# Attention scores of a fused block as sixteen 32x32 array tiles instead of masked full-array products

### Which function is being tuned?

```python
q = einsum('bse,edh->bsdh', x, Wq) + bq          # EMB 1024, D 32, HEADS 32
k = einsum('bse,edh->bsdh', x, Wk) + bk          # 8 key heads
v = einsum('bse,edh->bsdh', x, Wv) + bv
k = repeat(k, 4, axis=-1); v = repeat(v, 4, axis=-1)
scores = einsum('bsdh,bseh->bsde', q, k) / sqrt(32)
out = einsum('bsde,bseh->bsdh', softmax(scores, -1), v)
...
h = h + attn(layernorm(h)); h = h + ffn(layernorm(h))   # ffn: W plus 16 scaled rank-16 updates
```

### Which lines change?

The masked query copy on GpSimd is gone. The DRAM round trip delivers another layout: 8 groups x 4 token pairs fill each 32 partitions, and along a partition lie two tokens of each of the four positions, queries and keys side by side. It is written by four DMAs instead of one and read by four instead of one, and VectorE writes its source in two operations instead of one. The scores are 32 products on 32x32 tiles, 128 columns each: row tile `i` reads partitions 32i to 32i+31, column tile `r` writes partitions 32r to 32r+31, and each row tile writes a PSUM bank of its own. For that the score area is half of each of four banks, in `T` and `HT` together, so the scores also wait until `HT` has been read.

```diff
@@ -154,19 +154,20 @@
         ident = cst[:, C_ID:C_ID + P]
         perm = cst[:, C_PERM:C_PERM + P]
         mask_v = cst[:, C_MV:C_MV + R]
-        mask_q = cst[:, C_MQ:C_MQ + R]
         mask_k = cst[:, C_MK:C_MK + S]
 
-        T = ctx.enter_context(nc.psum_tensor("T", [P, L], F32))
+        TH = ctx.enter_context(nc.psum_tensor("TH", [P, 2 * L], F32))
+        T, HT = TH[:, 0:L], TH[:, L:2 * L]
+        SC = TH[:, :].rearrange("p (i n) -> p i n", i=4)[:, :, 0:256]
         Q = ctx.enter_context(nc.psum_tensor("Q", [P, L], F32))
-        HT = ctx.enter_context(nc.psum_tensor("HT", [P, L], F32))
         F = ctx.enter_context(nc.psum_tensor("F", [P, L], F32))
 
         O = F[:, 0:B * R * GV].rearrange("p (b r g) -> p b r g", b=B, r=R)
         OTOK = T[:, 0:256]
         OT = F[:, 768:1024].rearrange("p (q n) -> p q n", q=2)
 
-        scratch = [nc.dram_tensor(f"qk_scratch{i}", (2, G, P, D), F32, kind="Internal").ap()
+        scratch = [nc.dram_tensor(f"qk_scratch{i}", (G, 32, R, 2, D), F32, kind="Internal").ap()
                    for i in range(2)]
 
 
@@ -512,9 +513,9 @@
         htok = [sb(f"htok{i}", [P, K, P]) for i in range(2)]
         E = sb("E", [P, L])
         ET = sb("ET", [P, B * S, D])
-        QA, KB = sb("QA", [P, B, R, D]), sb("KB", [P, B, S, D])
-        qkc = sb("qkc", [P, 2, B, D])
-        qk, vt = sb("qk", [P, QK]), sb("vt", [P, G, 32])
+        KB = sb("KB", [P, B, S, D])
+        qkc = sb("qkc", [P, 2, R, 2, D])
+        qk, vt = sb("qk", [P, G, 2, D]), sb("vt", [P, G, 32])
         VB = sb("VB", [P, B * S, R, GV])
         on, ot = sb("on", [P, G, 32]), sb("ot", [P, G * D])
         vs = on[:, :, :].rearrange("p g n -> p (g n)")
@@ -527,9 +528,9 @@
 
         names = """x_in term_ready powers_ready q_ready tok_done hi_done whole_done lo_done trans_done htok_ready
                  var1_ready rs1_ready qk_done qk_evac v_done vt_ready vb_ready qk_written qk_in
-                 kb_ready qb_ready s_done sub_done exp_done et_ready o_done ot_ready ott_done otok_done
+                 kb_ready s_done sub_done exp_done et_ready o_done ot_ready ott_done otok_done
                  c_ready hi2_done lo2_done otok_read var2_ready h2b_ready f0_done f1_done y0_done y_ready
-                 y_out filled last_hi queries_split output_split output_split_pool dve_passed sp_passed dve_chain act_chain pool_chain""".split()
+                 y_out filled last_hi queries_split output_split output_split_pool dve_passed sp_passed pe_passed dve_chain act_chain pool_chain""".split()
         s = {n: sem(n) for n in names}
         LAST = GROUPS - 1
         k_halves = [slice(0, K // 2), slice(K // 2, K)]
@@ -583,15 +584,18 @@
 
                     wait("qk_evac", n + 1)
                     if later(n, 2):
-                        wait("qk_in", 16 * (n - 1))
-                    sp.dma_start(scratch[w].rearrange("i g t d -> t (i g) d"),
-                                 qk[:, :].rearrange("p (i d) -> p i d", d=D)).then_inc(s["qk_written"], 16)
-                    wait("qk_written", 16 * (n + 1))
-                    if later(n):
-                        wait("qb_ready", n)
+                        wait("qk_in", 64 * (n - 1))
+                    for r in range(R):
+                        sp.dma_start(scratch[w][:, :, r, :, :].rearrange("g t j d -> t g (j d)"),
+                                     qk[32 * r:32 * r + 32, :, :, :].rearrange("p g j d -> p g (j d)")).then_inc(s["qk_written"], 16)
+                    wait("qk_written", 64 * (n + 1))
+                    if later(n):
+                        wait("s_done", n)
                         wait("kb_ready", n)
-                    sp.dma_start(qkc[:, :, :, :].rearrange("p i b d -> p i (b d)"),
-                                 scratch[w].rearrange("i g (rs b) d -> (g rs) i (b d)", b=B)).then_inc(s["qk_in"], 16)
+                    for i in range(4):
+                        sp.dma_start(qkc[32 * i:32 * i + 32, :, :, :, :].rearrange("p b r j d -> p (b r j d)"),
+                                     scratch[w][:, 8 * i:8 * i + 8, :, :, :].rearrange("g (t b) r j d -> g t (b r j d)", b=2)).then_inc(s["qk_in"], 16)
 
                 def store(n):
                     wait("y_ready", n + 1)
@@ -654,14 +658,6 @@
                     pool.wait_ge(s["var1_ready"], n + 1)
                     g.tensor_tensor(rs1, var1, half[:, :], ALU.pow).then_inc(s["rs1_ready"], 1)
 
-                def queries(n):
-                    pool.wait_ge(s["qk_in"], 16 * (n + 1))
-                    if later(n):
-                        pool.wait_ge(s["s_done"], n)
-                    g.tensor_tensor(QA[:, :, :, :], qkc[:, 0, :, :].unsqueeze(2).to_broadcast([P, B, R, D]),
-                                    mask_q.unsqueeze(1).unsqueeze(3).to_broadcast([P, B, R, D]), ALU.mult).then_inc(s["qb_ready"], 1)
                 def scale_second(n, w):
 
                     pool.wait_ge(s["var2_ready"], n + 1)
@@ -676,7 +672,6 @@
                     powers_second(1)
                     term(2)
                     powers_first(2)
-                    queries(0)
                     scale_first(1)
 
                     for k in range(F_LO_POOL):
@@ -684,7 +679,6 @@
                         if k < F_LO_POOL - 1:
                             link(m)
                     m.then_inc(s["output_split_pool"], 1)
-                    queries(1)
                     powers_second(2)
                     scale_second(0, 0)
 
@@ -695,7 +689,6 @@
                         powers_first(i + 2)
                     if load:
                         scale_first(i + 1)
-                        queries(i + 1)
                     if ahead:
                         powers_second(i + 2)
                     if attend:
@@ -730,11 +723,11 @@
 
                 def keys(n):
 
-                    act.wait_ge(s["qk_in"], 16 * (n + 1))
+                    act.wait_ge(s["qk_in"], 64 * (n + 1))
                     if later(n):
                         act.wait_ge(s["s_done"], n)
                     for q in range(S):
-                        m = a_.activation(KB[:, :, q, :], qkc[:, 1, :, :], ACT.Copy, scale=mask_k[:, q:q + 1])
+                        m = a_.activation(KB[:, :, q, :].rearrange("p (r b) d -> p r b d", r=R), qkc[:, :, :, 1, :].rearrange("p b r d -> p r b d"), ACT.Copy, scale=mask_k[:, q:q + 1])
                         if q < S - 1:
                             link(m)
                     m.then_inc(s["kb_ready"], 1)
@@ -848,14 +841,19 @@
                 def values_second(w):
                     run(value_passes(w)[V_FIRST:]).then_inc(s["v_done"], 1)
 
-                def scores(n):
-                    pe.wait_ge(s["qb_ready"], n + 1)
+                def scores(n, last_turned):
+                    pe.wait_ge(s["qk_in"], 64 * (n + 1))
                     pe.wait_ge(s["kb_ready"], n + 1)
-                    for b in range(B):
-                        m = mm(T[:, P * b:P * b + P], QA[:, b, :, :].rearrange("p r d -> p (r d)"),
-                               KB[:, b, :, :].rearrange("p s e -> p (s e)"), start=True, stop=True)
+                    pe.wait_ge(s["htok_ready"], n + 1 if last_turned else n + 2)
+                    pe.sem_inc(s["pe_passed"])
+                    for b in range(2):
+                        for r in range(R):
+                            for i in range(4):
+                                at = slice(32 * i, 32 * i + 32)
+                                m = mm(SC[32 * r:32 * r + 32, i, P * b:P * b + P], qkc[at, b, r, 0, :],
+                                       KB[at, 2 * r + b, :, :].rearrange("p s e -> p (s e)"), start=True, stop=True)
                     m.then_inc(s["s_done"], 1)
 
                 def attention(n):
@@ -864,10 +862,12 @@
                     pe.wait_ge(s["vb_ready"], n + 1)
                     if later(n):
                         pe.wait_ge(s["y0_done"], n)
-                    for i in range(B * S):
-                        b, q = i // S, i % S
-                        m = mm(O[32 * q:32 * q + 32, b, :, :].rearrange("p r g -> p (r g)"),
-                               ET[:, i, :], VB[:, B * q + b, :, :].rearrange("p r g -> p (r g)"), start=True, stop=True)
+                    for b in range(B):
+                        for q in range(S):
+                            at = 8 * q + 4 * (b % 2) + b // 2
+                            m = mm(O[32 * q:32 * q + 32, b, :, :].rearrange("p r g -> p (r g)"),
+                                   ET[:, at, :], VB[:, B * q + b, :, :].rearrange("p r g -> p (r g)"), start=True, stop=True)
                     m.then_inc(s["o_done"], 1)
 
                 def attention_turned(n):
@@ -904,7 +904,7 @@
                     h_transposed(1, scored=False)
                     h_by_token(1, 1)
                     queries_keys_hi(1, 1)
-                    scores(0)
+                    scores(0, False)
                     queries_keys_lo(1, 1)
                     values_first(1, 1)
                     attention(0)
```

(20 more changed lines are left out.)

### Where does the old version spend its time?

The page is one execution under the profiler, slowest core; times in us unless marked ns, Lnnn a source line. Parts: engine busy times, 40 slices in busy tenths (PEclk is TensorE's granted clock), DMA queues, the critical chain, the costliest instruction groups (busy, mean ns, idle before and its releaser), DMA issues.

```text
span 551.1 us, 9473 instructions
## 1 busy us (share of the span) xinstructions
PE 494.3 (90%) x3440; PEld 396.0 (72%) x3440; DVE 428.3 (78%) x520; ACT 203.7 (37%) x261; POOL 250.2 (45%) x172
## 2 busy tenths in 40 slices
PE   0805997969999999999999999999999999999976
PEld 0302555758888888888888888888888888888854
DVE  5999998887778786877787777878787868776771
ACT  1111444533252624344343525351625344343410
POOL 5838664675171726253453617170716253441301
PEclk9966997979999999999999999999999999999978
DMA  7924200210203031212121120213030212111111
GB/s 288 403 110 155 94 0 10 49 38 11 39 21 78 15 72 35 63 38 48 38 48 42 44 57 29 57 28 76 10 76 24 66 43 48 38 38 39 39 38 40
DMA packets 51669, 34.24 MB, mean 62 GB/s; under 512 B 37538, under 2 KB 46242, under 8 KB 51394
## 3 DMA queue, kind: packets, MB, share of 16 engines
q1 hardware_dynamic: 51648, 33.99, 22.5%
HBM read 21.00 MB, written 12.98 MB: 62 GB/s over the span
## 4 chain that ended last, share of the span: by engine, by line
PE 71%; DVE 10%; issue 1%; ACT 1%; DVEq 0%
PE F L802 35%; PE Q L802 21%; PE T L857 5%; PE T L817 5%; PE HT L826 3%; DVE qk L988 2%; DVE ot L1018 2%; PE F L880 1%; PE T L882 1%; DVE on L945 1%; DVE fl L1055 1%; DVE rden L1013 1%; DVE E L1046 1%; DVE hl L975 1%; PE F L869 1%
## 5 line engine op out<-in xcount | busy, mean ns | idle before, releaser
L802 PE MATMUL F<-fh,hh 128*128 128x512 f32 x272 | 112.8, 415 | 1.1 <-ACT hh L763 1.1
L802 PE MATMUL F<-fl,hh 128*128 128x512 f32 x272 | 109.1, 401 | 0.0
L662 POOL TENSOR_TENSOR QA<-qkc,cst 128x1024 f32<-128x1024 f32 x17 | 41.7, 2450 | 130.6 <-DMA qkc<-qk_scratch 130.6
L802 PE MATMUL Q<-wh,hh 128*128 128x256 f32 (+1 forms) x272 | 94.0, 364 | 0.0
L802 PE MATMUL Q<-wl,hh 128*128 128x256 f32 (+1 forms) x272 | 87.5, 340 | 0.0
L802 PE MATMUL F<-fh,hl 128*128 128x512 f32 x272 | 71.7, 406 | 0.0
L763 ACT ACTIVATE hh<-hw 128x512 fp32r<-128x512 f32 x34 | 21.5, 633 | 132.4 <-DVE hw L1027 130.9
L802 PEld LDWEIGHTS F<-fh,hh 128*128 128x128 f32 x272 | 52.5, 193 | 14.9 <-ACT hh L763 1.5
L802 PEld LDWEIGHTS F<-fl,hh 128*128 128x128 f32 x272 | 52.4, 193 | 11.1
L802 PEld LDWEIGHTS F<-fh,hl 128*128 128x128 f32 x272 | 51.2, 188 | 11.6
L802 PEld LDWEIGHTS Q<-wh,hh 128*128 128x128 f32 x272 | 51.9, 191 | 7.2 <-ACT hh L723 0.2
(11 more groups left out here) (142 smaller groups left out, 843.5 us busy)
## 6 DMA issues: line engine op xcount, KB each, us to landing
out_rows<-E SPq DMA_DIRECT2D x64, 128.0 KB
qk_scratch<-qk SPq DMA_DIRECT2D x17, 256.0 KB, 3.2
qkc<-qk_scratch SPq DMA_DIRECT2D x17, 256.0 KB, 2.7
stage<-in_wt SPq DMA_DIRECT2D x2, 2048.0 KB, 14.2
ring<-in_wq SPq DMA_DIRECT2D x8, 512.0 KB, 8.3
wsum<-in_wkv SPq DMA_DIRECT2D x1, 2048.0 KB, 21.5
xc<-in_x SPq DMA_DIRECT2D x32, 64.0 KB, 2.4
lora_a<-in_fa SPq DMA_DIRECT2D x1, 1024.0 KB, 5.1
```

Source lines behind the costliest of these rows:

```text
L662: g.tensor_tensor(QA[:, :, :, :], qkc[:, 0, :, :].unsqueeze(2).to_broadcast([P, B, R, D]), mask_q.unsqueeze(1).unsqueeze(3).to_broadcast([ ...
L802: return [lambda n=n, t=t, k=k, a=a: mm(dst, t[:, k, :], a[:, k, cols], start=(n == 0), stop=(n == 3 * K - 1)) for n, (t, k, a) in enumera ...
```

### How fast was the old version?

| | before |
|---|---|
| median of three runs | 552.5 us |
| span of the profiled execution | 551.1 us |
| TensorE busy | 494.3 us (90%) |
| VectorE busy | 428.3 us (78%) |
| GpSimd busy | 250.2 us (45%) |
| ScalarE busy | 203.7 us (37%) |
| score products, 16 instructions a group | 33.1 us busy, idle before them 0.0 |
| masked query copies (GpSimd) | 17 x 2450 ns |
| chain that ended last | TensorE 71%, VectorE 10% of the span |

### Faster or slower?

New time over old: 1.0278, so slower.

The changed kernel takes 566.72 us, median of four runs (566.13 to 573.34), against 552.41 us before: a ratio of 1.0278 (1.0242 to 1.0314). It is slower by 14.3 us. The spans of the two profiled executions are 564.9 and 551.1 us, 13.8 us apart.

A forecast was written before the change was run, and what follows sets the result against it. The prediction took TensorE, 90% busy, to bound the loop. From 552.5 us it took 13.6 us for shorter scores and added 4.3 us for the longer evacuation, about 543; it predicted 543.5 us, range 537 to 552.

The forecast's parts named there:

- the round trip of queries and keys through DRAM: Queries and keys via DRAM: three more issues a side add 2.3 us, smaller transfers win back perhaps 1.3 us.
- Just about use up the slack: Masked keys before the scores: extra DMA time and longer evacuation nearly fill 1.2 us of slack; little stalling expected.
- the tiles run side by side: Score products on TensorE: 32 small products take 0.9 us, saving about 0.8 us a pass, 13.6 us over 17 groups.
- the stated rival: Scores: only column tiles run side by side, scores stay at 1.7 us, about 557 us; chance of slower 0.16.
- the second evacuation: VectorE evacuation of queries and keys: two 256-column operations take about 1.0 us, 0.25 us more, 4.3 us in all.
- the forecast's sum: Whole kernel: 552.5 us less 13.6 us for the scores plus 4.3 us for the evacuation, about 543 us.

### Why was the prediction wrong?

543.5 us was forecast, with a range of 537 to 552, and 566.72 us was measured: the other side.

- **Main cause: the round trip of queries and keys through DRAM was costed from the wrong read.** The forecast took one DMA issue at 0.39 us from the old single transfer, so that three more on each side add 2.3 us, and gave 1.3 us back for the smaller transfers, for which it had no row: 1.0 us net. The slack of the keys before the scores was 1.2 us, and so little stalling was expected, and none was put into the sum. Measured, the four writes occupy the queue 1.4 us longer than the one before, and the smaller transfers win just that back: from the first write's issue to the first read's it is 3.47 us before and after. But each of the four new reads takes 0.66 us to issue, 2.89 us for four, 2.5 us more than the one before, and only 0.3 us of that comes back. The keys arrive 8.50 us after the evacuation instead of 6.34 us, 2.2 us later instead of 1.0. TensorE then waits for them about 0.9 us in a steady pass, 18.0 us in all. With one write and one read in a DRAM layout that suits them, and the small tiles kept, the kernel took 543.8 us, with no wait there; with the scores merely placed later in TensorE's order and the DMAs untouched, 554.2 us.
- **The estimate would have been right for other reads.** The kernel before with four writes and four reads of its own form lost 0.8 us on the round trip, and its steady pass didn't grow (555.7 us in all). With the small tiles and four DMAs each way, in a layout read with one partition stride, the kernel took 546.3 us. So it is not the count of DMAs. Reads on fewer DMA engines (547.7 us, 0.316 us an issue) and reads in runs of 2 KB (544.8 us, 0.418 us an issue) aren't slow to issue either. Left over is that the slow read steps through its 32 partitions as 8 groups times 4 token pairs; which property of it costs the 0.25 us an issue isn't settled.
- **"Just about use up the slack" was read as safe.** It isn't: with no slack left, disturbances reach TensorE. Four passes around the ends of the loop cost 9.1 us, against 6.6 us for eleven steady ones (the rest of the execution is 1.9 us shorter, so the spans differ by 13.8 us). In one of the four the reads start 1.9 us late and TensorE waits 2.76 us; after a wait of 2.49 us in another the granted clock fell to 0.50, and eight products took 0.43 us instead of 0.23 us. In the kernel before, the scores keep their distance of 25.93 to 25.97 us through these passes. With four DMAs each way and keys 0.7 us early in a steady pass, TensorE still waited 2.7 us in five other passes; with one DMA each way and keys 2.3 us early it waited for them in none. In each of the four passes a packet of the instruction queue, about 16 KB, moves beside the writes, beside the reads or between them. One moves beside the reads of an ordinary pass of 26.53 us, too, and one beside a write of the kernel before, so the cause of the disturbance stays open.
- **Right: the tiles run side by side.** The scores took 0.99 us instead of 1.70 us, so the stated rival (row tiles one after another, 557 us) falls, though the time came out on its side. The size was a little off: with 0.1 us ahead of the block the gain is 0.6 us a pass, not 0.8 us. With the score products run twice a pass grew by 0.84 us, so the block's length is real.
- **Right: the second evacuation.** 0.25 us a pass were forecast; the kernel before with two evacuations instead of one took 556.1 us, 0.25 us a pass. Taking it out of the kernel with one DMA each way (which then writes by two) gave 541.5 us, against 543.8 us.
- **Luck: 543.8 us with one DMA each way is not the forecast's sum come true.** From the second score block to the last, over 15 passes, that kernel gained 5.1 us, where 0.55 us a pass (0.8 less 0.25) would be 8.3 us. Of the 9.5 us between the spans (551.1 and 541.6 us) the other 4.4 lie in the first pass and at the end, where the granted clock was higher than before (0.76 against 0.54, 0.67 against 0.50 in stretches of 7 and 5 us), and the forecast had nothing there.

So a steady pass divides like this, by differences between kernels: 25.95 us before; 26.20 us with two evacuations alone, 0.25 us more; 25.62 us with the tiles and one DMA each way besides, 0.58 us less; 26.55 us with the change's own DMAs, 0.93 us more for the late keys. Together 0.60 us more than before.

### What carries over to other kernels?

When a transfer is recut, take its cost from a transfer of the same access form: on the same queue the issue of one DMA took 0.32 us (median) for reads of 16 and 80 KB here and 0.66 us for reads of 64 KB in another form, and issues add up one after another. Look for a layout in DRAM in which one stride covers all partitions on either side; here one write and one read then did what eight DMAs did, and with one evacuation besides the kernel took 541.5 us, against 552.9 us before and 566.7 us with the change as it was made. A slack that a change is expected to use up exactly should be priced as a loss: here it was overdrawn by about 1 us, and four disturbed passes cost more than eleven steady ones.

### What did the runs show of the hardware?

- A write in 128 runs of 2 KB and a read in 1,024 runs of 256 B brought 256 KB to DRAM and back in 5.35 us from the end of the evacuation; 2,048 runs of 128 B and 256 runs of 1 KB took 6.34 us.
- The number of DMA engines can be counted from the small packets: 8 for a read whose outermost step is 8, 16 where it is 32, 10 where it is 40. Fewer engines didn't lengthen an issue: 0.316 us with 8 and 10, 0.445 us with 16 in the same layout.
- 64 instructions of the 32x32 form follow each other every 13 ns in steady state (0.84 us for the second block). Row tiles or column tiles first makes no difference (541.5 and 541.2 us). By an estimate from the old products, 0.21 us for 128 columns, sixteen side by side would take 0.43 us; so their columns alone don't explain the time, and what does was not tried.
